# A graph kernel's edge stage: VectorE adds the node sums of a step behind its eight chunk one-hots and both takings-apart

### What does this kernel compute?

```python
e = edge_feats @ W_e + b_e                       # 200,000 x 64 by 64 x 128
m = relu(e + node_feats[src])                    # a gather of 200,000 rows
agg = segment_sum(m, dst, num_segments=n)        # the node sums
h = agg + (1.0 + eps) * node_feats
# two dense layers with a batch norm, a residual and a layer norm; then three times:
hw = h @ W
agg = segment_sum(hw[src] * norm[:, None], dst, num_segments=n)
h = relu(agg + b)                                # then a residual and a layer norm
```

### Which lines change?

VectorE makes all eight one-hots of step s+1 and the second taking-apart of step s-1 before it waits for the window of step s and adds it. The work is the same.

```diff
@@ -1158,17 +1158,16 @@
                     window_hot(s + 1)
                     if s >= 1:
                         take_apart(2 * (s - 1))
-                    for i in range(4):
+                    for i in range(J):
                         chunk_hot(J * (s + 1) + i)
                 if s >= 1:
+                    if s + 1 == G:
+                        take_apart(2 * (s - 1))
+                    take_apart(2 * (s - 1) + 1)
                     ve.wait_ge(win_added, s)
                 if s == FLAG_STEP:
                     raise_flag()
                 add_window(s, at)
-                if s >= 1:
-                    if s + 1 == G:
-                        take_apart(2 * (s - 1))
-                    take_apart(2 * (s - 1) + 1)
                 if s == 6:
                     find_bad()
                 if s == 8:
@@ -1178,9 +1177,6 @@
                     ins.then_inc(bias_ok, 1)
-                if s + 1 < G:
-                    for i in range(4, J):
-                        chunk_hot(J * (s + 1) + i)
             for m in range(2 * (G - 1), 2 * G):
                 take_apart(m)
```

### Where does the old version spend its time?

How to read it: one execution, slowest core, us unless ns; L and a number is a source line. 1 busy time by engine, 2 the same in 40 slices (tenths; PEclk the granted TensorE clock), 3 DMA queues, 4 the chain that set the end, 5 groups by cost and what they waited for, 6 DMA issues and landing times.

```text
span 3410.0 us, 49408 instructions
## 1 busy us (share of the span) xinstructions
PE 2739.5 (80%) x16231; PEld 2306.7 (68%) x16231; DVE 2225.3 (65%) x4059; ACT 1604.6 (47%) x2880; POOL 1525.8 (45%) x1632
## 2 busy tenths in 40 slices
PE   3777777777777777777777777777799999999995
PEld 3666666666666666666666666666578888888884
DVE  7666666666666666666666666667778874445445
ACT  2444444444444444444444444445455554445442
POOL 6666666666666666666666666664200000000000
PEclk9667777777777777777777777767899999999998
DMA  5333333333433333343333333333223323333333
GB/s 197 102 108 110 108 108 107 107 109 109 111 108 110 108 108 107 108 110 109 110 110 108 108 107 107 109 109 98 99 103 148 148 98 143 148 130 134 130 142 96
DMA packets 145446, 394.76 MB, mean 116 GB/s; under 512 B 36829, under 2 KB 100153, under 8 KB 139817
## 3 DMA queue, kind: packets, MB, share of 16 engines
q1 hardware_dynamic: 93356, 278.06, 22.3%
q0 software_dynamic: 50176, 102.50, 14.2%
q10 hardware_dynamic: 1662, 10.97, 0.8%
HBM read 286.59 MB, written 104.80 MB: 115 GB/s over the span
## 4 chain that ended last, share of the span: by engine, by line
PE 57%; DVE 18%; issue 13%; another core or an unknown queue 9%; ACT 2%; DMA 1%; DVEq 0%; POOL 0%; SPq 0%; ACTq 0%
PE psE L855 13%; PE psE L991 12%; PE psA L991 12%; PE psA L885 11%; PE psS L869 7%; DVE z L1131 7%; DVE work L1139 2%; DVE work L1119 2%; DVE work L1138 2%; DVE onehot L1125 1%; DMA work<-in_edge_cols 1%; PE psS L872 1%; PE psA L962 1%; ACT z L731 1%
## 5 line engine op out<-in xcount | busy, mean ns | idle before, releaser
L679 POOL DMA_INDIRECT work<-in_x_flat,idx x1568 | 1496.7, 955 | 862.1 <-remote 433.1
L855 PE MATMUL psE<-we,work 65*128 65x128 f32 x3136 | 728.2, 363 | 574.2 <-issue 527.3
L855 PEld LDWEIGHTS psE<-we,work 65*128 65x128 f32 x3136 | 578.4, 253 | 680.2 <-issue 661.0
L725 ACT ACTIVATE z<-psA 128x490 int32 x392 | 227.3, 580 | 1244.9 <-remote 604.0
L1131 DVE TENSOR_SCALAR z<-iota_r,key,scale 128x490 bf16<-128x490 f16 x1568 | 715.8, 519 | 0.0
L885 PE MATMUL psA<-z 128*128 128x245 bf16 x3136 | 660.7, 388 | 0.0
L1143 DVE TENSOR_TENSOR acc<-psS,acc 128x144 f32 x196 | 60.4, 308 | 783.3 <-remote 783.2
L731 ACT ACTIVATE z<-iota_c,low 128x128 bf16<-128x128 f16 x1568 | 476.9, 390 | 0.0
L885 PEld LDWEIGHTS psA<-z 128*128 128x128 bf16 x3136 | 369.1, 137 | 124.2 <-issue 0.6
L991 PE MATMUL psE<-wide,halves 128*128 128x500 f32 (+1 forms) x2058 | 447.6, 375 | 5.8 <-ACT halves L808 5.4
L869 PEld LDWEIGHTS psS<-onehot,work 128*128 128x128 f32 x3136 | 436.5, 222 | 9.7 <-ACT work L712 1.3
(11 more groups left out here) (162 smaller groups left out, 1581.4 us busy)
## 6 DMA issues: line engine op xcount, KB each, us to landing
counts<-adjacency SPq DMA_DIRECT2D x36, 3062.5 KB, 9.8
adjacency<-work SPq DMA_DIRECT2D x392, 245.0 KB
work<-in_edge_cols SPq DMA_DIRECT2D x196, 256.0 KB
work<-in_x_flat,idx POOLq DMA_INDIRECT x1568
counts<-adjacency SPq DMA_DIRECT2D x3, 1592.5 KB, 6.2
acc<-in_x_cols ACTq DMA_DIRECT2D x1, 3136.0 KB
xn<-in_x_rows ACTq DMA_DIRECT2D x1, 3136.0 KB, 31.5
x_spill<-xn SPq DMA_DIRECT2D x12, 256.0 KB, 2.2
```

The costliest lines, as they stand in the source:

```text
L679: gp.indirect_dma_start(gath[0:size(g), g % R, j, :], None, x_flat[:, :], bass.IndirectOffsetOnAxis(ap=idx[0:size(g), g, j:j + 1], axis=0) ...
L725: act.activation(taken[:, w % TAKEN, :, :], ring[:, bass.ds(at, 2 * HC)].rearrange("p (a n) -> p a n", a=ODD), ACT.Copy).then_inc(evac_ok, 1)
L855: mm = pe.matmul(psE0[0:n, j, :], eaT[0:FE + 1, g % RE, j, 0:n], we[:, :], start=True, stop=True)
```

### How fast was the old version?

| | before |
|---|---|
| time, median of 3 runs | 3412.58 us (3412.0 to 3413.94) |
| profiled execution | 3411.8 us, span 3410.0 us |
| TensorE matmul busy | 2739.5 us (80%) |
| VectorE busy | 2225.3 us (65%) |
| ScalarE busy | 1604.6 us (47%) |
| GpSimd busy | 1525.8 us (45%) |
| one gather on GpSimd | 955 ns, with 0.30 us of idle time in front of it |
| one second field of a taking-apart (L1139) | 653 ns |
| stretch 1000 to 1500 us | TensorE busy 377.78, VectorE 327.87, GpSimd 315.74 us; PEclk 0.75 |
| edge stage | to about 2395 us of the span |

### What happened to the run time?

Run time went up by 0.52%.

The kernel after takes 3429.9 us (median of 8, 3429.43 to 3433.98) against 3412.46 us before on the same chip: ratio 1.0052, 95% interval 1.0041 to 1.0063, 17.4 us slower. The forecast was 3354 us, range 3210 to 3435 us, with a gain as the likeliest case.

What follows compares the result with a forecast made beforehand. The prediction took the loop bringing the window product's signal round as the bound, not VectorE's work. Its one gain, 0.3 us in each of 196 steps, made 59 us and so 3354 us, range 3210 to 3435 us.

Steps and rivals of the forecast that it cites:

- What bounds a step is the loop that brings the window's signal round, not VectorE's work: Edge stage: no engine is full; VectorE runs dry once per step for the window product's signal, 4.1 us each.
- The second taking-apart may lie on the path: Edge stage: its store holds back SyncE's edge-column load; moved ahead, load up to 2.5 us sooner, 196 x 0.3 = 59 us.
- They fit: 3.1 of 4.1 us: VectorE, before the sum: four chunk one-hots (1.83 us) and a taking-apart fit the idle 4.1 us; 3.1 us follow the sum.
- The way to slower: Sum waits for late evacuation and taking-apart, 0.8 us every second step; if on the loop, 78 us lost, 3491 us; slower 0.26.
- The cap of 10.0 us a step by the gathers: GpSimd's eight gathers at 1.25 us, 10.0 us a step, limit the gain to 1.9 us a step or 370 us.

### Why was the prediction wrong?

**The main cause of the loss** is the second taking-apart in front of the node sum. SyncE issues the load of edge columns behind the store of that taking-apart, so the load now ran ahead of the sum, and with it came late sums. In 34% of the steps the sum started over 0.3 us behind the signal that it used to follow at once (mean delay over all steps 0.43 us), and the load's time swung from 2 us behind the gathers' restart (the first gather of a step, which waits for the same signal), where it always stood before, to 2 us ahead of it. One wait that let SyncE load only behind the sum, with VectorE's order wholly that of the change, made every sum of the 160 steps counted punctual and took the ratio from 1.0052 (3429.9 against 3412.46 us) to 1.0003 (3385.55 against 3384.62 us, another chip). So the loss hangs on the early load, and so do the late sums. With the taking-apart in front, a sum is late when ScalarE's second evacuation, for which the taking-apart waits, ends less than about 1.3 us ahead of the gathers' restart. In the kernel before it ended 1.16 us ahead on the mean, and under 1.35 us ahead in 77% of the steps; with all one-hots made ahead of the sum it came sooner (5.00 us with them alone, 4.30 us with the whole change and the load held), and the early load took a part of that back (2.40 us).

By which way the early load costs is shown in part. Of the two, measured alone: with the old order and the sum alone put behind the taking-apart (1.33 us late in each step) the kernel took 3438.63 against 3412.02 us, 26.6 us more; with the load alone moved to 0.78 us ahead of the gathers it took 3412.72 us, no more; moved to 5.49 us ahead it took 3437.16 us, 25.1 us more. At the rate of the late sums (0.125 us of step per 1.33 us of delay) the 0.43 us would cost 0.040 us a step or 7.7 us in 191 steps. That is an estimate, and the trace of the kernel after does not bear it out step by step: its steps with a late sum took 12.034 us, the others 12.057 us. Behind the last block of gathers, where no gather hides the sum, another 3.0 us were lost to late sums; there the held load does not help, as 2.5 us stay lost with it (33.4 us from the last block of gathers to the start of the last sum, against 31.0 us on the same chip with the one-hots alone moved; on the first chip 34.0 us after and 31.0 before). Together these make up to 10.7 of the 17.4 us. The rest was not split: the load's swinging time, and 61 gathers held up by VectorE (4 before), are possible parts of it. The one-hots moved alone cost 6.5 us (3391.1 against 3384.62 us) with every sum on time, at a granted clock of 0.757 against 0.813, yet the whole change, these one-hots in it, cost 0.9 us when the load was held for the sum, so the parts do not simply add.

The sums behind the last block of gathers, first in the timeline of the kernel before, then after:

```profile
2369.58 0.31 DVE L1143 TENSOR_TENSOR acc<-psS,acc 128x144 f32 x1 [4.13 <-remote]
...
2377.48 0.31 DVE L1143 TENSOR_TENSOR acc<-psS,acc 128x144 f32 x1
...
2385.55 0.29 DVE L1143 TENSOR_TENSOR acc<-psS,acc 128x144 f32 x1
...
2388.64 0.30 DVE L1143 TENSOR_TENSOR acc<-psS,acc 128x144 f32 x1
```

```profile
2384.14 0.30 DVE L1143 TENSOR_TENSOR acc<-psS,acc 128x144 f32 x1
...
2393.99 0.30 DVE L1143 TENSOR_TENSOR acc<-psS,acc 128x144 f32 x1
...
2401.77 0.29 DVE L1143 TENSOR_TENSOR acc<-psS,acc 128x144 f32 x1
...
2402.21 3.27 PE L869 MATMUL psS<-onehot,work 40*128 40x72 f32 x16 [3.45 <-DVE acc L1143]
...
2406.16 0.31 DVE L1143 TENSOR_TENSOR acc<-psS,acc 128x144 f32 x1 [1.82 <-PE psS L872]
```

These are the last four sums of each. Before, they lie 7.90, 8.07 and 3.09 us apart; after, 9.85, 7.78 and 4.39 us, and TensorE's last window waits for the sum: it begins at 2402.21, 0.44 us behind the start of the sum at 2401.77.

**"What bounds a step is the loop that brings the window's signal round, not VectorE's work."** Half held. VectorE's work is not the bound: it was idle for 783 us in front of the sums before, and 545 us less of that brought nothing. But the loop was taken for one through take-apart, store and load. It is paced by the gathers: with seven in place of eight a step fell from 11.975 to 10.575 us and the kernel from 3412.02 to 3146.28 us. (The kernel with seven leaves an eighth of the rows out.) Behind the last block of gathers the kernel before does two steps in 7.90 and 8.07 us (2369.58, 2377.48, 2385.55), the second of them without an edge product.

**"The second taking-apart may lie on the path, through its store and the next load; the load goes out up to 2.5 us sooner; 0.3 us a step gained."** This is the step that failed. The load did go out sooner, by 2.35 us on the mean (2.10 us behind the first gather, then 0.25 us ahead of it), and TensorE's idle time in the edge products fell only from 118.7 to 107.3 us in 500 us. Loads 2.9 us sooner, with nothing else moved, changed nothing (3412.72 against 3412.02 us), and 7.6 us sooner lost 25.1 us. The idle time of 1.88 us in front of an edge product was read as late columns. The profile named "issue" for it, and in 500 us of the kernel before TensorE's matmuls waited 1.9 us for the columns in all. The 59 us that were forecast had no other term, so the gain was put on a wait that the loads do not end.

**"They fit: 3.1 of 4.1 us."** Held for the one-hots, for which no sum was late (moved alone). It did not hold for the taking-apart, which cannot start before the evacuation, whenever VectorE is free: 80.1 us of its waits in 500 us. The evacuation was read as late in every second step, from two steps; over 160 steps of the kernel before it was too late in 77%.

**The way to slower, 0.8 us late in every second step, 78 us.** The late sum came true, and its size was wrong: 34% of the sums were late, by 0.43 us over all steps, near the 0.4 us that was assumed (in part by luck, as the share of late steps was read off two steps), but the price was about a tenth of the delay where it was measured alone, not all of it. TensorE's next window, which waits for the sum, starts by its records 4.3 us behind the gathers' restart on the mean before, so most of a delay has room. 17.4 us were lost, not 78, and the early load, which the prediction counted as the gain, went with them.

**The cap of 10.0 us a step by the gathers.** It was worked out from the issue pitch of 1.25 us. With seven gathers the step was 1.40 us shorter; if each of the eight costs that much (an estimate), they are 11.2 of 11.98 us, and there was hardly room for a gain at all.

### What carries over to other kernels?

Idle time in front of an engine's instruction is a place for work only if that work can start there: look at what the moved instruction itself waits for, since in an in-order queue its wait is handed on to all behind it, here to a sum and, over a store in another engine's queue, to a load. How often it will wait is counted over many steps, not read off two. Before a wait is taken for the bound, take one unit off each suspect: one gather less moved this kernel by 265.7 us, and nothing that was done on VectorE or SyncE brought any gain. Where an issue in one queue is tied to a store that has nothing to do with it, an explicit wait for the event that it should follow gives its timing back when the other queue is reordered.

### What did the runs show of the hardware?

A gather on GpSimd is held by VectorE's window one-hot (L1125, two inputs from SBUF, 0.75 us), but only if the one-hot started first. Two lines of the kernel after:

```profile
1228.88 0.75 DVE L1125 TENSOR_TENSOR onehot<-rel,iota_w 128x576 f32<-128x576 f32 x1
...
1228.93 1.52 POOL L679 DMA_INDIRECT work<-in_x_flat,idx  x1 [0.30 <-issue]
```

The gather starts 0.05 us into the one-hot and takes 1.52 us in place of 0.95 us. Over all gathers of the kernel after from step 20 on, those that started 0.034 to 0.5 us behind the start of a window one-hot took 1.07 to 1.53 us and ended some 0.8 us behind its end; four that started 0.022 to 0.032 us behind it were not held (0.95 us), and none that started ahead of one was. In the kernel before the one-hot nearly always started 0.4 us into a gather, and 4 of 1,408 gathers were over 1.0 us (61 after). The Trainium skill, SBUF — State Buffer, in "SBUF: two separate sides", says that the port pair shared by VectorE and GpSimd is an exclusive lock that an instruction with two SBUF inputs takes against a GpSimd operation that reads SBUF, and that whoever starts first holds it to its end; the traces agree for a gather that comes second (1.52 against 0.95 us). They do not for a one-hot that comes second: in the kernel before those that started inside a gather took 0.744 to 0.755 us, no longer than others.

Holding them cost little: with 161 gathers held by about 0.5 us each the kernel was 6.5 us slower, and GpSimd waited 2.3 us for the signal in each step of the kernel before. The step follows the number of gathers (1.40 us less with one less, where their issue takes 1.25 us each). While they run, TensorE's records of the edge product stand about 0.7 us apart for several instructions (matmuls and weight loads of the kernel after at 1221.72, 1222.42, 1223.12, 1223.85, 1224.55 and 1225.25), and the next gather, which waits for the window's signal, starts 5.2 us behind the recorded end of its last matmul, mean of the kernel before. Once the gathers are over, two of its last three sums, which wait for the same signal, start within 0.5 us of that end. What ties TensorE's progress to the gathers the runs do not show, and it stays open, as does why a load 5.49 us ahead of the gathers lengthens each step by 0.135 us.
